# A fused attention and mixture-of-experts layer: projections run one step further ahead of the attention steps, and another engine issues the padding

**Profile.** One profiled execution on the slowest core, in us unless ns is written; L12 is line 12 of the kernel. 1 busy time (PEld: TensorE's weight loads), 2 busy tenths in 40 slices (PEclk: granted clock), 3 DMA queues, 4 the chain that ended last, 5 costly groups with the idle time before them and its releaser, 6 DMA issues.

```text
span 672.0 us, 16186 instructions
## 1 busy us (share of the span) xinstructions
PE 576.0 (86%) x4916; PEld 449.2 (67%) x4917; DVE 390.1 (58%) x1286; ACT 243.5 (36%) x493; POOL 331.7 (49%) x328
## 2 busy tenths in 40 slices
PE   6946689999999978688578599999999999983993
PEld 2542647667584947475545499989988898873872
DVE  2061438678584847688482266666666666552864
ACT  2303121515242333430321155555555455540224
POOL 4042120665756565737277155666666556561212
PEclk9979799999999998796688799999999999996998
DMA  6968493784939299979932355555555556536995
GB/s 238 232 145 207 109 238 76 193 252 122 302 103 288 74 279 347 320 234 396 293 130 105 90 146 164 152 159 155 162 152 149 159 162 165 156 119 255 417 411 198
DMA packets 125804, 135.34 MB, mean 201 GB/s; under 512 B 76856, under 2 KB 107071, under 8 KB 125120
## 3 DMA queue, kind: packets, MB, share of 16 engines
q1 hardware_dynamic: 104128, 91.60, 47.6%
q0 software_dynamic: 12672, 34.10, 13.4%
q10 hardware_dynamic: 8960, 9.06, 4.1%
HBM read 74.79 MB, written 60.96 MB: 202 GB/s over the span
## 4 chain that ended last, share of the span: by engine, by line
PE 19%; DMA 11%; issue 7%; DVE 5%; SPq 4%; ACTq 2%; POOL 2%; DVEq 2%; ACT 1%; POOLq 0%
PE bank L699 16%; DMA prod<-expert_rows 5%; DMA wgu_sb<-pick_rows 3%; PE bank L918 2%; ACTq L593 2%; SPq L389 2%; POOL expert_rows L459 2%; DMA pick_rows<-prod,ids 2%; DVE prod L1284 1%; DVE prod L1308 1%; SPq L391 1%; DVEq L261 1%; DMA expert_rows<-stage,pos 1%; DVE ids L1291 1%; SPq L408 0%
## 5 line engine op out<-in xcount | busy, mean ns | idle before, releaser
L490 POOL DMA_INDIRECT pick_rows<-prod,ids x136 | 134.5, 989 | 102.9 <-DVE ids L1291 40.7
L459 POOL DMA_INDIRECT expert_rows<-stage,pos x128 | 127.5, 996 | 72.6 <-issue 35.9
L699 PE MATMUL bank<-prod 128*128 128x128 f32 x1088 | 134.7, 277 | 1.0 <-issue 0.7
L699 PEld LDWEIGHTS bank<-prod 128*128 128x128 f32 x1088 | 127.8, 193 | 3.4 <-issue 2.9
L450 POOL TENSOR_SCALAR wgu_sb<-wgu_sb,t_mask 128x512 f32<-128x512 f32 x28 | 43.6, 1567 | 111.0 <-DVE wgu_sb L1043 111.0
L699 PE MATMUL bank<-wd_sb,wqkv_sb 128*128 128x512 f32 x192 | 86.5, 608 | 7.5 <-DMA wqkv_sb<-in_wqkv 6.1
L1284 DVE COPY prod<-wgu_sb 128x512 f32 x136 | 57.5, 465 | 59.0 <-issue 40.3
L699 PE MATMUL bank<-wgu_sb 128*32 128x64 f32 x2048 | 62.7, 297 | 25.1 <-issue 16.3
L699 PEld LDWEIGHTS bank<-wgu_sb 128*32 128x32 f32 x2048 | 60.1, 138 | 30.3 <-issue 30.3
L658 ACT ACTIVATE prod<-bank,kept 128x256 f32<-128x256 f32 x136 | 57.0, 470 | 41.6 <-PE bank L699 24.5
L699 PEld LDWEIGHTS bank<-wd_sb,wqkv_sb 128*128 128x128 f32 x192 | 36.7, 194 | 51.9 <-issue 45.0
(11 more groups left out here) (144 smaller groups left out, 790.2 us busy)
## 6 DMA issues: line engine op xcount, KB each, us to landing
prod<-expert_rows SPq DMA_DIRECT2D x136, 132.0 KB
wgu_sb<-pick_rows SPq DMA_DIRECT2D x32, 512.0 KB, 14.3
wgu_sb<-in_wgu SPq DMA_DIRECT2D x2, 2560.0 KB, 16.7
expert_rows<-pad_rows ACTq DMA_DIRECT2D x4, 1056.0 KB, 16.7
wd_sb<-in_xT SPq DMA_DIRECT2D x8, 512.0 KB, 4.1
q_slots<-wd_sb SPq DMA_DIRECT2D x16, 256.0 KB, 4.8
k_slots<-wd_sb SPq DMA_DIRECT2D x16, 256.0 KB, 4.0
wgu_sb<-q_slots SPq DMA_DIRECT2D x16, 256.0 KB, 4.3
```

The source lines that it names most:

```text
L459: pool.indirect_dma_start(xs, bass.IndirectOffsetOnAxis(ap=pos[e % 2][:, i, k:k + 1], axis=0), stage[:, i, k, :], None, bounds_check=XROWS ...
L490: pool.indirect_dma_start(z, bass.IndirectOffsetOnAxis(ap=ids[par][:, j:j + 1], axis=0), y_sb[par][:, j, :], None, bounds_check=TOPK * NTO ...
L699: return pe.matmul(dst, lhsT, rhs, start=(k == 0), stop=(k == n - 1))
```

**Timings so far.**

| what | before |
|---|---|
| profiled execution, its time and its span | 673.85 us, span 672.0 us |
| busy: PE / DVE / ACT / POOL | 576.0 / 390.1 / 243.5 / 331.7 us |
| PE busy from 0 to 34 us, and from 34 to 68 us | 27.3 and 18.6 us |
| PE busy from 102 to 238 us (four stretches of 34 us) | 33.25, 33.96, 33.21, 33.21 us |
| PE busy and granted clock, 238 to 272 us | 28.32 us, 0.90 |
| the same, 272 to 300 us | 22.57 us, 0.82 |
| the same, 300 to 330 us | 18.68 us, 0.73 |
| scatter of rows (L459) | 128 instructions, 996 ns each |
| first expert tile's transposes start | 379.47 us |

**Task.**

```python
def attn(x):                      # x: (4, 1024, 256), 16 heads of 16
    Q, K, V = (x @ W.T for W in (Wq, Wk, Wv))          # each as (b, s, h, hd)
    scores = einsum('bshd,bstd->bsht', Q, K) / sqrt(hd)
    return einsum('bsht,bstd->bshd', softmax(scores), V).reshape(b, s, dm) @ Wfc.T

def ffn(t):                       # router: sigmoid, bias, 2 of 4 groups, then top 4 of 32
    idx, w = route(t, router_weight, router_bias)      # w scaled to a sum of 2.5
    h = silu(einsum('th,eih->tei', t, gate_w)) * einsum('th,eih->tei', t, up_w)
    sel = take_along_axis(einsum('tei,ehi->teh', h, down_w), idx[:, :, None], axis=1)
    return (sel * w[:, :, None]).sum(1) + shared_expert(t)

x = layernorm(x + attn(x))
x = layernorm(x + ffn(x))
```

**Patch.** Step s now projects chunk s+1. Chunks 0 and 1 are projected ahead of the steps, chunk 7 in step 6, and step 7 is written out for TensorE without a projection, with the ranks and the shared down-projection of chunk 3 between the output projection of chunk 4 and its transposes. SyncE reads queries and keys at the beginning of a step, not right behind their writing. VectorE does both halves of the score shifts before the softmax weights. In the straight part, ScalarE stages the last tile of chunk 4 behind the exponentials of chunk 7. The padding is issued by SyncE, behind the weight transfers, and no longer by ScalarE. At the end of the kernel VectorE takes the adding of the picks in two halves.

```diff
 # SyncE
-            for s in range(CH + 2):
-                a, p, q = s, s - 1, s - 2
+            def write_qk(a):
+                write_slots(q_slots, QT, a, 2, S["q_wr"])
+                write_slots(k_slots, KT, a, 4, S["k_wr"])
+
+            write_qk(0)
+            read_q(0)
+            read_k(0)
+            write_v(0)
+            load_xT(2)
+            write_qk(1)
+            write_v(1)
+            load_xT(3)
+            for s in range(1, CH + 2):
+                a, r, p, q = s + 1, s, s - 1, s - 2
+                if chunk(r):
+                    read_q(r)
+                    read_k(r)
+                if chunk(p):
+                    read_v(p)
+                if chunk(q):
+                    write_o(q)
+                    read_o(q)
+                    load_x(q)
+                if chunk(a):
+                    write_qk(a)
+                    write_v(a)
+                    if chunk(a + 2):
+                        load_xT(a + 2)
                 if s == CH:
...
-                if chunk(q):
-                    write_o(q)
-                if chunk(p):
-                    read_v(p)
-                if chunk(q):
-                    read_o(q)
-                    load_x(q)
-                if chunk(a):
-                    write_slots(q_slots, QT, a, 2, S["q_wr"])
-                    write_slots(k_slots, KT, a, 4, S["k_wr"])
-                    read_q(a)
-                    read_k(a)
-                    write_v(a)
...
+            for part in range(PAD_PARTS):
+                n = NE // PAD_PARTS
+                sp.dma_start(xs[0:NE * REGION, :].rearrange("(e r) c -> r e c", r=REGION)
+                             [0:P, part * n:(part + 1) * n, :],
+                             pad_rows[:, :].unsqueeze(1).broadcast_to([P, n, ROW])).then_inc(S["pads"], 16)
             sp.wait_ge(S["gu_ready"], 2 * (LAST + 1))
 # ScalarE
+            evacuate(0)
+            evacuate(1)
+            for s in range(1, CH):
+                a, p, q, b, e = s + 1, s - 1, s - 2, s - 3, s - 4
+                exponents(p)
                 if chunk(q):
                     copy_o(q)
                 if chunk(e):
                     stage_rows(e)
-                if s != 1:
+                if chunk(a):
                     evacuate(a)
...
             copy_o(6)
-            stage_rows(4)
+            stage_rows(4, (0, 1, 2))
             exponents(7)
+            stage_rows(4, (3,))
...
-            for part in range(PAD_PARTS):
-                front_pads(part)
 # TensorE
+            project(0)
+            pe.wait_ge(S["consts"], NCONST)
+            pe.wait_ge(S["small_w"], NSMALL)
+            project(1)
+            for s in range(1, CH - 1):
+                a, p, q, b, e = s + 1, s - 1, s - 2, s - 3, s - 4
+                score(p)
                 if chunk(q):
                     weigh(q)
                 if chunk(b):
...
-                if s != 1:
-                    project(a)
+                project(a)
                 if chunk(b):
                     turn(b)
                     router(b)
...
+            score(6)
+            weigh(5)
+            out_project(4)
+            count_picks(3)
+            shared_down(3)
+            turn(4)
+            router(4)
             score(7)
             weigh(6)
 # VectorE
-            for s in range(CH):
+            for s in range(1, CH):
                 p, b, e = s - 1, s - 3, s - 4
-                if chunk(p):
-                    for hf in range(HALF):
-                        shift(p, hf)
-                        weights(p, hf)
+                for hf in range(HALF):
+                    shift(p, hf)
+                for hf in range(HALF):
+                    weights(p, hf)
                 if chunk(b):
                     residual(b)
+                if chunk(e) and s < CH - 1:
+                    add_shared(e)
                 if chunk(e):
-                    add_shared(e)
                     place(e)
                 if chunk(b):
                     normalise(b)
+                if s == CH - 1:
+                    add_shared(e)
+                if chunk(b):
                     route(b)
+            place(4)
             shift(7, 0)
             shift(7, 1)
-            place(4)
...
             for g in range(CH + 2):
                 if chunk(g):
-                    add_picks(g)
+                    add_picks(g, (0, 1))
                 if chunk(g - 2):
                     scale_mean(g - 2)
                 if chunk(g - 1):
                     moments(g - 1)
+                if chunk(g):
+                    add_picks(g, (2, 3))
```

More of the change, by code:

```diff
@@ L348, in _ @@
                     sp.dma_start(wd_sb[:, 0:WD_EARLY * DM], wd[:, 0:WD_EARLY * DM]).then_inc(S["big_w"], 16)
-                    sp.wait_ge(S["s_ready"], 2 * CH)
-                    width = GU_EARLY * KC * 2 * EI
-                    sp.dma_start(wgu_sb[:, 0:width], wgu[:, 0:width]).then_inc(S["big_w"], 16)
-                if chunk(q):
-                    write_o(q)
-                if chunk(p):
-                    read_v(p)
-                if chunk(q):
-                    read_o(q)
-                    load_x(q)
-                if chunk(a):
-                    write_slots(q_slots, QT, a, 2, S["q_wr"])
-                    write_slots(k_slots, KT, a, 4, S["k_wr"])
-                    read_q(a)
-                    read_k(a)
-                    write_v(a)
-                    if chunk(a + 2):
-                        load_xT(a + 2)
+            sp.wait_ge(S["s_ready"], 2 * CH)
+            width = GU_EARLY * KC * 2 * EI
+            sp.dma_start(wgu_sb[:, 0:width], wgu[:, 0:width]).then_inc(S["big_w"], 16)
             sp.wait_ge(S["o_ready"], 2 * CH)
@@ L589, in expand_late @@
                                    ACT.Copy, scale=t2_mask[:, t2:t2 + 1]).then_inc(S["ptx_late"], 1)
[L591 to L595, removed]
-            for s in range(CH):
-                a, p, q, b, e = s, s - 1, s - 2, s - 3, s - 4
-                if s == 1:
-                    evacuate(a)
-                if chunk(p):
-                    exponents(p)
+            evacuate(0)
[3 more added lines that the diff above has]
+                exponents(p)
                 if chunk(q):
@@ L702, in out_project @@
                 pe.wait_ge(S["o_rd"], 32 * (b + 1))
-                pe.wait_ge(S["evac"], 6 * min(b + 3, CH))
+                pe.wait_ge(S["evac"], 6 * min(b + 4, CH))
                 if b:
@@ L772, in project @@
                 pe.wait_ge(xT_loaded[a % 2], 16 * (a // 2 + 1))
-                if a >= 3:
-                    pe.wait_ge(S["res_ready"], 2 * (a - 2))
+                if a >= 4:
+                    pe.wait_ge(S["res_ready"], 2 * (a - 3))
                 for j in range(6):
@@ L830, in gates @@
                 if b < LATE:
-                    pe.wait_ge(S["evac"], 6 * (b + 4))
+                    pe.wait_ge(S["evac"], 6 * min(b + 5, CH))
                 elif b < LAST and f == 0:
@@ L848, in gates @@
                 last.then_inc(S["gu_ready"], 1)
[L850 to L855, removed]
-                    project(a)
-                if chunk(p):
-                    score(p)
+            project(0)
[5 more added lines that the diff above has]
+                score(p)
                 if chunk(q):
@@ L870, in _ @@
                     router(b)
-                    if b < LATE:
-                        gates(b, 0)
-                        gates(b, 1)
+                    gates(b, 0)
+                    gates(b, 1)
+            score(6)
[5 more added lines that the diff above has]
+            router(4)
             score(7)
@@ L1327, in _, with add_picks @@
             label_rows(quads * 2 - 1, 1, quads * 32 - 32)
-            def add_picks(g):
-                for t in range(TPC):
+            def add_picks(g, tiles):
+                for t in tiles:
                     dve.wait_ge(z_loaded[g % ZWAYS][t], 16 * (g // ZWAYS + 1))
```

**Outcome.** Change in run time: -3.9%.

The changed kernel takes 646.72 us (median of four, 645.86 to 648.96), beside 675.5 us for the kernel before on the same chip: a ratio of 0.9609, with a 95% interval of 0.9568 to 0.9649. (The ratio is the recorded one that belongs to this interval; the quotient of the two medians is 0.957.) The profiled execution has a span of 645.2 us, where it was 672.0.

What follows compares the result with a forecast made beforehand. Everything ahead of the expert loop, which can't start before GpSimd's last scatter at 370.70 us, was taken as the bound. Gains of 10 + 5 + 4 + 8 = 27 us gave 674 - 27 = 647 us, range 638 to 659.

Steps and rivals of the forecast that it cites:

- The two gaps of the first steps: TensorE's waits of 8.73 and 11.43 us before early scores: a 10.57 us projection fills each, gaining 10 us.
- The lead is carried along unchanged: From about 62 to 238 us TensorE is all but full, so the 10 us lead neither grows nor shrinks.
- Step 7 without a projection: TensorE in step 7: the missing 10.57 us projection comes back in part, since chunk 4's layernorm needs covering; 5 us.
- The wait ahead of chunk 5: GpSimd's 9.07 us idle, with ScalarE 6.45 us behind a scatter before chunk 7's exponentials: 4 us gained.
- The wait ahead of chunk 6: GpSimd's 11.42 us idle, with ScalarE issuing padding for 16.31 us: 8 us gained, GpSimd's scatters then the limit.
- The way to the other side: SyncE's line delays the next chunk's writes; TensorE waits some 6 us in six steps, near 683 us; slower by over 1%: 0.03.
- The expert loop keeps its length: The expert loop, behind GpSimd's last scatter, stays as long as before, so only time ahead of it is gained.

Runs made afterwards that it cites:

- the kernel with the lead alone: Changed kernel with padding back on ScalarE, chunk 4's staging whole and VectorE's order as before; later weight transfers kept: 659.21 us, ratio 0.9815.

**Why the prediction was right in time and partly wrong in its reasons.**

The forecast was 647 us, in a range of 638 to 659, and 646.72 us were measured. Its frame held: everything ahead of the expert loop ends with GpSimd's last scatter, and this scatter was issued at 342.79 us instead of 370.70, 27.9 us earlier. The time fell by 28.8 us between the medians (675.5 to 646.72) and by 26.9 between the two profiled executions.

The main causes are two, about half of the gain each. One is TensorE's projections one step ahead, with what came along: a step 7 written out without a projection, and the first expert weights loaded later. With the padding given back to ScalarE and the small reorderings undone, these alone took the kernel from 673.26 to 659.21 us (12.5 us by the ratio, interval 8 to 17). The other is the padding in SyncE's hands: with it given back to ScalarE and the rest of the change in place, the kernel took 658.62 us, 12 us more. The steps of the forecast, in the order of the pipeline:

**The two gaps of the first steps: right.** TensorE had waited 8.73 and 11.43 us for queries and keys on their way through DRAM, and the forecast put a projection of 10.57 us into each and counted 10 us. The scores of chunk 2 started at 62.74 us instead of 72.33, 9.6 us earlier, with one projection more already done. Reading queries and keys right behind their writing again, with the projections still ahead, left the time at 646.64 us: it was the lead of TensorE's projections that did it, and the place of SyncE's reads had no part that these timings resolve.

**The lead is carried along unchanged: nearly.** At the scores of step 7, 7.1 us of the 9.6 were left (211.88 us against 218.98). GpSimd's first scatter of chunk 3 nevertheless came 10.1 us earlier (230.30 us against 240.38). The other 3 us go with TensorE's order in step 7: the matmuls that count the ranks of chunk 3 now stand ahead of its shared down-projection and start 11.2 us behind the scores of that step, where it was 14.7, and the scatter follows them by 7.2 us, and by 6.7 before. No run put this order back alone, so that it gave the 3 us is read from the timeline. The 10 us that were counted came out on GpSimd's line partly by luck: the forecast gave nothing for the ranks.

**Step 7 without a projection: mis-sized.** 5 us were counted. On TensorE, the scores of chunk 7 came 16.9 us earlier (237.15 us against 254.04), so the lead grew by 9.8 us there. About 5 us are what the missing projection of 10.57 us left, after TensorE's wait of 2.84 us for the layernorm and transposes and router matmuls at a lower granted clock (0.80 from 230 to 256 us; the router's took 3.62 us instead of 1.97). The other 4.89 us are a third wait in front of the scores of chunk 7, which the forecast had not counted. TensorE's timeline before and after, the scores of step 7, the counting of the ranks, the transposes and the scores of chunk 7:

```profile
218.98 7.76 PE L699 MATMUL bank<-wgu_sb 128*32 128x64 f32 x256
...
233.68 0.44 PE L758 MATMUL bank<-ranks_sb,ident 128*128 128x160 f32 x2
...
254.04 7.76 PE L699 MATMUL bank<-wgu_sb 128*32 128x64 f32 x256 [4.89 <-issue]
```

```profile
211.88 7.76 PE L707 MATMUL bank<-wgu_sb 128*32 128x64 f32 x256
...
223.12 0.43 PE L766 MATMUL bank<-ranks_sb,ident 128*128 128x160 f32 x2
...
230.95 1.97 PE L821 MATMUL bank<-ident,prod 128*128 128x128 f32 x8 [2.84 <-DVE prod L1024]
...
237.15 7.76 PE L707 MATMUL bank<-wgu_sb 128*32 128x64 f32 x256
```

The third wait is of the kind of the first two: SyncE had issued the last read of chunk 7's keys by 251.45 us, 2.6 us ahead of the scores, and behind the two gaps of the first steps these distances are 2.2 and 2.0 us. Of the 9.8 us only 4.7 arrived on GpSimd (from 10.1 us ahead at chunk 3 to 14.8 at chunk 4), since its sixteen scatters of chunk 3 run back to back into those of chunk 4: 0.97 us each and 0.30 between them. So the 5 us counted for the end came out, for a reason that the forecast gave only for later chunks.

**The wait ahead of chunk 5: the cause was named wrongly.** ScalarE had stood 6.45 us behind a scatter before the exponentials of chunk 7; the forecast gave 4 us for the split of that staging. GpSimd's gain between chunks 4 and 5 was 6.0 us, but with the staging whole again the kernel took 647.33 us, no measurable difference. The full diff also moves a transfer of 3 MB of expert weights behind the loop over the steps, and the forecast passed over it:

```diff
                 if s == CH:
...
-                    sp.wait_ge(S["s_ready"], 2 * CH)
-                    width = GU_EARLY * KC * 2 * EI
-                    sp.dma_start(wgu_sb[:, 0:width], wgu[:, 0:width]).then_inc(S["big_w"], 16)
...
+            sp.wait_ge(S["s_ready"], 2 * CH)
+            width = GU_EARLY * KC * 2 * EI
+            sp.dma_start(wgu_sb[:, 0:width], wgu[:, 0:width]).then_inc(S["big_w"], 16)
```

It is issued at 258.29 us before and at 273.51 after, though everything around it comes earlier. The 2.5 MB for the down-projections moved too, behind the transfers of chunk 7's values and chunk 6's output (issued at 256.40 us before, 254.24 after). With both put back at their old place in the program the kernel took 653.99 us, 5.4 us more by the ratios and 7.3 by the medians, chunk 4 to chunk 5 went from 24.3 back to 29.5 us (30.2 before), and ScalarE waited 8.10 us for a scatter of chunk 3 to land, although its staging was still split. From the issue of the scatter to the staging that waited for it, it was 12.7 us before, 3.1 in the changed kernel and 13.2 with the weights put back, and the DMA share between the first scatters of chunks 3 and 4 was 0.98, 0.55 and 1.05. The step that failed is that the wait on a landed scatter was read as a matter of ScalarE's order, when what else the DMA engines carried made it long. How much of the 6 us is the weights' is known roughly only, since the run that put them back issued them earlier (230.17 and 241.03 us) than the kernel before had. What the split would bring with the weights early, as in the kernel before, no run tried.

**The wait ahead of chunk 6: right cause, size dependent on the rest.** 8 us were counted for taking the padding from ScalarE; between chunks 5 and 6 the lead grew by 7.3 us, and 3.92 us of GpSimd's 11.42 us of waiting ahead of chunk 6 remained, now for its positions. But this term does not stand alone. In the kernel before, the move of the padding by itself gave only 2.6 us (ratio 0.9961, 0.9932 to 0.999), since the positions of chunk 6 ended the wait next. In the changed kernel, the padding given back to ScalarE cost 12 us (658.62 us), with ScalarE held for 22.03 us instead of 16.31. The later place of the 3 MB of weights brings them closer to the padding in time. With the padding issued by SyncE, one run moved the weights alone: SyncE was held for 24.51 us with them early, and for 34.42, 32.09 and 30.19 us in the three traces with them late. That this crowding is also why the issue on ScalarE went from 16.31 to 22.03 us is argued from these rows; no run moved the weights with the padding on ScalarE.

In the Trainium skill, "DMA: Bandwidth & Descriptors" says under "Rules for kernel authors" that issuing from several engines gives no bandwidth, since all of it runs on the same 16 DMA engines, and only saves the issuer's time. The runs agree: the same four transfers gave 12 us by holding SyncE, for 34.42 us, and no longer ScalarE, for 22.03.

**The way to the other side: did not occur.** SyncE's single line was feared to starve TensorE by some 6 us a step. From 28 to 230 us TensorE's listed waits in the changed kernel come to 5.1 us in all, and none is put down to a transfer of queries or keys; only the 1.9 us ended by issue could be such waits, as the 11.43 us of the kernel before were:

```profile
PE bank L707 <- issue: 1.9, 2, 1.0
PE bank L707 <- ACT wd_sb L583: 1.6, 2, 0.8
PE bank L707 <- ACT prod L583: 1.6, 2, 0.8
```

**The expert loop keeps its length: right.** From the first expert tile to the end it is 294.7 us before and 295.8 after.

On GpSimd's line the gains were 10.1, 4.7, 6.0 and 7.3 us, 28.0 together, where 10, 5, 4 and 8 had been counted. That the figures lie so near is luck in part: 3 of the first 10 us are the ranks' and not the first steps', and the weight transfers, which were not counted, are worth 5.4 to 7.3 us by the run that put them back, where the split staging had been credited with 4. Not settled is how much the written-out step 7 gives without the lead, which no run tried, and how the 12.5 us divide between the first steps and the weights: the two effects were measured in kernels that differ in the padding.

**What to carry to other kernels.**

A gap behind a round trip through DRAM is filled by putting independent work into it one step ahead; it is worth the gap at most (of the 20.2 us of waiting 9.6 came back at once, and of the 10.57 us of work done ahead about 5 at the end), and it reaches the end only through whatever comes last, here a line of scatters that runs back to back. When a wait ends with a transfer's landing, look first at what else is on the DMA engines in that stretch, and at where the diff has moved a large load, before crediting an engine's order. A cost on one engine in front of the critical line is worth the distance to the next latest input only, so it may be worth 3 us in one kernel and 12 in another: measure it both added to the kernel before and removed from the changed one.

**What the runs showed of the hardware.**

The time for which an engine is held by issuing the same four transfers of 1,056 KB is no constant. It was 16.31 us on ScalarE in the kernel before, 22.03 and 20.65 us on ScalarE with another 3 MB of weights issued about 15 us ahead, 24.36 and 24.51 us on SyncE with those weights early, and 30.19 to 34.42 us on SyncE with them late:

```profile
291.15 20.65 ACTq L604 DMA_DIRECT2D expert_rows<-pad_rows  x4
```

```profile
303.97 24.36 SPq L377 DMA_DIRECT2D expert_rows<-pad_rows  x4
```

The first is the kernel with the lead alone, the second the kernel before with the padding on SyncE. In the Trainium skill, "Perfetto Trace Analysis" describes under "DMA Instruction — HWDGE (DVE, Sync)" that the profiled time runs until all descriptors have been generated and the issuing sequencer is free again. That agrees with the activation behind the 22.03 us of padding, which shows 21.86 us of idle time ended by issue. Why the issue takes so much longer beside other transfers, no run here shows.

A further surprise was how late a scatter can land beside such loads. In the changed kernel the scatters issued between 230 and 256 us had a median time to landing of 3.7 us. With the 2.5 and 3 MB of weights issued at 230.17 and 241.03 us it was 9.3 us, and a staging waited for a scatter until 13.2 us behind its issue.
